# Layers 2 and 3 of an MLP issued half a pair of tiles later, in a fused embedding and interaction kernel

**Trace summary.** One profiled execution on the slowest core, in us unless ns is written; L12 is line 12 of the kernel. 1 busy time (PEld: TensorE's weight loads), 2 busy tenths in 40 slices (PEclk: granted clock), 3 DMA queues, 4 the chain that ended last, 5 costly groups with the idle time before them and its releaser, 6 DMA issues.

```text
span 536.1 us, 9717 instructions
## 1 busy us (share of the span) xinstructions
PE 388.2 (72%) x3968; PEld 350.4 (65%) x3968; DVE 208.2 (39%) x156; ACT 161.3 (30%) x314; POOL 257.3 (48%) x278
## 2 busy tenths in 40 slices
PE   0710667664698669956898768965998768979997
PEld 0700656553587568845887657864987667868886
DVE  5701976501324533450434513433343513446102
ACT  1300442241312343214312332322432332326330
POOL 6773454636445554555355562455645463450000
PEclk9999987877799779985899577997899778989999
DMA  8921561465113143312413153131623131132031
GB/s 231 276 63 28 154 187 31 109 151 142 46 35 82 36 107 101 68 48 62 139 39 74 36 112 84 29 76 44 150 56 76 34 84 44 34 66 52 5 57 27
DMA packets 66211, 43.88 MB, mean 82 GB/s; under 512 B 51697, under 2 KB 56392, under 8 KB 66060
## 3 DMA queue, kind: packets, MB, share of 16 engines
q1 hardware_dynamic: 55924, 25.48, 19.6%
q0 software_dynamic: 8704, 17.84, 12.9%
q10 hardware_dynamic: 1560, 0.24, 0.3%
HBM read 37.78 MB, written 5.76 MB: 81 GB/s over the span
## 4 chain that ended last, share of the span: by engine, by line
PE 53%; another core or an unknown queue 24%; issue 8%; DVE 6%; ACT 5%; DMA 2%; ACTq 1%; SPq 0%; DVEq 0%
PE p_sel L379 24%; PE p_gram L401 9%; PE p_mlp L422 7%; PE p_turn L353 5%; PE p_mlp L459 3%; ACT feats L546 3%; PE p_mlp L416 2%; DVE low L651 2%; DVE p_gram L642 2%; DVE onehot L672 2%; ACT feats L569 2%; DMA prods<-in_table 1%; DMA square<-prods 1%; PE p_mlp L471 1%
## 5 line engine op out<-in xcount | busy, mean ns | idle before, releaser
L325 POOL DMA_INDIRECT rows<-in_table,index x272 | 256.7, 944 | 223.3 <-PE p_turn L353 109.1
L379 PE MATMUL p_sel<-onehot,high 125*128 125x256 f32 x576 | 168.1, 322 | 91.4 <-ACT feats L569 33.6
L672 DVE TENSOR_TENSOR onehot<-ids_all,p_rows 128x2048 fp32r<-128x2048 int32 x72 | 163.2, 2283 | 179.1 <-PE p_sel L379 122.7
L379 PEld LDWEIGHTS p_sel<-onehot,high 125*128 125x128 f32 x576 | 126.0, 219 | 98.7 <-issue 71.4
L379 PE MATMUL p_sel<-onehot,low 125*128 125x256 f32 x576 | 160.8, 309 | 1.6 <-issue 1.0
L379 PEld LDWEIGHTS p_sel<-onehot,low 125*128 125x128 f32 x576 | 126.4, 220 | 2.8 <-issue 2.7
L546 ACT ACTIVATE feats<-p_turn 128x512 f32<-128x512 f32 (+1 forms) x80 | 80.0, 1000 | 80.7 <-PE p_turn L353 42.6
L401 PEld LDWEIGHTS p_gram<-feats 128*54 128x54 f32 x2048 | 74.9, 161 | 44.5 <-issue 36.0
L401 PE MATMUL p_gram<-feats 128*54 128x52 f32 x2048 | 82.9, 245 | 28.3 <-ACT feats L546 13.8
L584 ACT ACTIVATE prods<-p_gram 118x416 f32<-118x416 f32 x64 | 33.2, 519 | 149.4 <-remote 126.5
L569 ACT ACTIVATE feats<-p_sel 128x128 f32<-128x128 f32 x144 | 44.0, 442 | 95.1 <-remote 49.8
(11 more groups left out here) (29 smaller groups left out, 89.8 us busy)
## 6 DMA issues: line engine op xcount, KB each, us to landing
ids_all<-in_ids_t SPq DMA_DIRECT2D x25, 256.0 KB, 4.0
square<-prods SPq DMA_DIRECT2D x62, 87.8 KB
rows<-in_table,index POOLq DMA_INDIRECT x272
prods<-in_table SPq DMA_DIRECT2D x9, 448.0 KB
pairs<-square SPq DMA_DIRECT2D x14, 117.0 KB
ids_all<-in_ids_t SPq DMA_DIRECT2D x1, 1152.0 KB
dense<-in_x_t SPq DMA_DIRECT2D x1, 896.0 KB
ids_all<-in_ids_t SPq DMA_DIRECT2D x6, 128.0 KB
```

Source lines behind the costliest of these rows:

```text
L325: pool.indirect_dma_start(out=rows[a][:, f, :], out_offset=None, in_=tables[f], in_offset=bass.IndirectOffsetOnAxis(ap=index[:, (2 * i + a ...
L379: mm = pe.matmul(p_sel[bank][:, half * PAIR:half * PAIR + PAIR], part[k][0:VP, c, :], hot, start=(c == 0 and part is high), stop=(c == VC ...
L672: nc.vector.tensor_tensor(onehot[k % RING][:, :, :], at, of, ALU.is_equal).then_inc(s_onehot, 1)
```

**Starting point.**

- time, median of 3 runs: 536.09 us (535.41 to 537.47)
- the profiled execution: its own time, and its span: 538.21 us, 536.1 us
- mean granted clock of TensorE: 0.879
- TensorE matmuls busy: 388.2 us (72%)
- GpSimd busy: 257.3 us (48%)
- VectorE busy: 208.2 us (39%)
- ScalarE busy: 161.3 us (30%)
- TensorE in selections, waiting for a copy by ScalarE (L569): 33.6 us, 9 times
- TensorE ahead of layer 3 (L471), idle: 13.3 us, 6 times

**Reference program.**

```python
e = jnp.stack([tbl_0[ids[:, 0]], ..., tbl_25[ids[:, 25]]], axis=1)      # (2048, 26, 128)
combined = jnp.concatenate([dense[:, None, :], e], axis=1)              # (2048, 27, 128)
interactions = jnp.einsum('bfd,bgd->bfg', combined, combined)
z = jnp.concatenate([dense, interactions[:, IU0, IU1]], axis=1)         # upper triangle, 351
h = jnp.concatenate([z, dense], axis=1)                                 # (2048, 607)
h = jnp.maximum(h @ W_top1 + b_top1, 0.0)                               # 512
h = jnp.maximum(h @ W_top2 + b_top2, 0.0)                               # 256
y = h @ W_top3                                                          # 1
```

**Modification.** Layers 2 and 3 of pair i-1 leave the second half of pair i. They are issued in the first half of pair i+1: block 0 of layer 2 behind selection 4, block 1 behind selection 6, and layer 3 behind selection 8. On VectorE `relu2` and `result` move accordingly, and the one-hot of selection 3 of the next pair follows directly on that of selection 2. The last pair's second half keeps the layer 2 of pair 6 where it was. HELD is 4, SEL is 9.

```diff
--- before.py
+++ after.py
@@ -487,6 +487,11 @@
                         gram(i - 1, 1, range(NH * q, NH * q + NH))
                     for k in selections(q, first, second) if not first else ():
                         select(i, k, first, second)
+                        if not (first or second):
+                            if k in (HELD, HELD + 2):
+                                layer2(i - 2, both, ((k - HELD) // 2,))
+                            if k == SEL - 1:
+                                layer3(i - 2, both)
 
                 if second:
                     pe.wait_ge(s_weights, 112)
@@ -503,12 +508,10 @@
                                 select(i + 1, q)
                     if first and q < HELD:
                         select(1, q, second=True)
-                    if q in (2, 3) and not first:
+                    if q in (2, 3) and not (first or last):
+                        select(i + 1, q)
+                    if q in (2, 3) and last:
                         layer2(i - 1, both, (q - 2,))
-                        if not last:
-                            select(i + 1, q)
-                    if q == NQ - 1 and not (first or last):
-                        layer3(i - 1, both)
 
             pe.wait_ge(s_ident, 1)
             pair(0, first=True)
@@ -704,6 +707,11 @@
                 own = slice(0, PAIR)
                 for k in range(HELD, SEL):
                     make_onehot(i, b, k)
+                    if k == SEL - 3 and not second:
+                        relu2(i - 2, own, 0)
+                if not second:
+                    relu2(i - 2, own, 1)
+                    result(i - 2, 2 * (i - 2), own)
                 if not last:
                     make_onehot(i + 1, 1 - b, 0)
                 if second:
@@ -715,11 +723,12 @@
                     relu1(i - 1, own, m)
                     if m % 2 == 1 and not last:
                         make_onehot(i + 1, 1 - b, m // 2 + 1)
-                for m in range(M2):
-                    relu2(i - 1, own, m)
-                    if m == 0 and not last:
-                        make_onehot(i + 1, 1 - b, HELD - 1)
-                result(i - 1, 2 * (i - 1), own)
+                if last:
+                    for m in range(M2):
+                        relu2(i - 1, own, m)
+                    result(i - 1, 2 * (i - 1), own)
+                else:
+                    make_onehot(i + 1, 1 - b, HELD - 1)
 
             for k in range(HELD):
                 make_onehot(1, 1, k)
```

**Estimate beforehand.** TensorE was taken to bound a pair's second half, round trips with ScalarE the first; -4.3 and +4.6 us gave net +0.3 us a pair, +2 us in all: 538 us, between 527 and 548.

**Effect.** New time over old: 1.032, so slower.

The changed kernel takes 552.72 us (median of 10 runs, 547.75 to 556.32) against 535.84 us of the kernel before on the same chips: ratio 1.032, 95% interval 1.028 to 1.036. It is slower by 3.2%, about 17 us. The profiled execution took 553.22 us with a span of 551.0 us, at a mean granted clock of 0.844.

What follows compares the result with a forecast made beforehand.

Steps and rivals of the forecast that it cites:

- the second half would lose 4.3 us a pair: Second half of a pair, said bound by TensorE: -4.8 us dense work, -1.1 wait before layer 3, +1.6 one-hot wait.
- The first half would grow by 4.6 us: First half of a pair: +4.8 us moved work, +1.9 slow clock, +1.0 copy of y, -3.1 waits and slow clock filled.
- The first block of layer 2 was to take 1.9 us more at half clock: First half: the first moved block runs where the clock is about half, 1.9 us more a pair.
- The selections' waits for ScalarE were to shrink by some 11 us: First half: the second block fills some 11 of 33.6 us of selections' waits for ScalarE, 1.8 us a pair.
- The wait for the one-hot of the third selection: Second half: without layer 2's first block as cover, the third selection waits 1.6 us for its one-hot.
- The wait of layer 1 for the copy of y: First half: layer 1 waits for the copy of y behind one group of transpositions, about 1.0 us.

**Why the prediction was wrong.**

The prediction was 538 us, between 527 and 548; the kernel took 552.7, 3.2% more than before.

- **The step that failed: the second half would lose 4.3 us a pair, because TensorE bounds it.** It rested on TensorE being busy 25.8 of 27.7 us there at full clock. The window read for it, 330.3 to 358 us of the kernel before, ends too early: TensorE then stood idle until `gram` at 360.44, 4.34 us after its last work. The half gave up its 4.8 us of layers 2 and 3 and went from 29.1 us on average to 29.6. The main cause of the measured outcome is that this work had been free in its old place and was not free in its new one. Behind the third group of transpositions the second half lasts 12.7 to 12.9 us before and, but for one pair, after. GpSimd issues eight gathers of rows there, one each 1.25 us, and while they land TensorE's signals reach the other engines up to 6.7 us late. With three quarters of layer 2 left out of the kernel before, 2.6 us a pair, these 12.7 us stayed in five of six pairs, while in the last pair, behind which there are no gathers, the same stretch fell from 4.5 to 1.9 us; the kernel took 533.0 us beside 533.3. With no gathers behind the first pair, the stretch fell to 7.9 us in the kernel before and 5.9 us in the changed one, and the half got shorter by the change, 24.3 to 23.4 us.
- **Two errors that partly cancel.** The forecast added 4.6 us in each of six first halves (27.6 us) and took 4.3 us from each of six second halves (25.8 us), for a sum of 2 us. By the traces the six first halves grew by 10.1 us, 4.8 us of it in pair 7, and the six second halves by 2.6 us. That the time came out only 15 us off is in part luck: the sums of both halves were wrong.
- **The reading behind it.** The ends of TensorE's matmuls are modelled, and the forecast has no term for the 4 to 7 us in which work seemed done and its receivers still stood idle. These idle times were real. In the kernel before, ScalarE waited for a transposition and VectorE for layer 3, and they went on at 359.70 and 359.88 us, over 4 us after the ends shown; the trace that the forecast was read from has these rows.
- **The first half would grow by 4.6 us: the size was off, the price was real.** It grew by 1.1 us on average over pairs 2 to 6. Gathers run beside it as well, which may be why; with none behind the first pair it grew by 3.0 us. In pair 7 only one gather runs beside the first half, and there it grew by the whole 4.8 us. Two windows of the kernel before, both halves of pair 7 with the tail (length, then busy us of PE, PEld, DVE, ACT, POOL, granted clock, DMA share, GB/s):

```profile
480.20:498.15 17.95, 16.81 (x226) 16.32 (x227) 10.99 (x5) 11.65 (x28) 0.95 (x1) 0.92 0.22 46
498.15:536.10 37.95, 33.32 (x429) 29.70 (x428) 7.04 (x21) 9.25 (x15) 0.00 (x0) 1.00 0.17 30
```

and of the kernel after:

```profile
489.82:512.53 22.71, 21.57 (x244) 20.36 (x244) 7.18 (x5) 12.13 (x28) 0.95 (x1) 0.87 0.17 36
512.53:551.00 38.47, 34.12 (x436) 30.58 (x436) 7.20 (x22) 9.44 (x15) 0.00 (x0) 0.99 0.17 30
```

- **The terms inside the first half.** The first block of layer 2 was to take 1.9 us more at half clock. Its durations in the six pairs were 1.9 to 3.2 us, 2.4 us more over all six and not 11. The selections' waits for ScalarE were to shrink by some 11 us: they fell from 33.6 to 24.4 us. `gram`'s waits for a copy and for nothing that the profile names rose by more, from 13.8 to 29.5 and from 11.8 to 27.4 us.
- **The wait for the one-hot of the third selection, 1.6 us a pair: seen as forecast, 1.25 to 1.5 us, and without a price.** With the one-hot made 5 us earlier the wait was gone and the kernel took 550.2 us, at a ratio to the kernel before of 1.037 against 1.032, with overlapping intervals. In the kernels without gathers the wait stands in the half that got shorter by only 0.9 us.
- **The wait of layer 1 for the copy of y, 1.0 us: not seen as a wait.** What the new place of layer 3 cost was its own time ahead of the first group of transpositions: the end of the half came later by it, 29.1 to 30.2 us. With layer 3 put behind the third group the half was 29.1 us again, and the kernel took 544.8 us, at a ratio to the kernel before of 1.028 against 1.032, with overlapping intervals.
- **A lower clock as the cause:** the mean granted clock fell from 0.879 to 0.844, yet TensorE's busy time did not rise (388.2 to 385.6 us). The clock went down with the idle stretches: it was 0.86 from 296 to 303 us, where TensorE was busy for 0.05 us, and 0.50 from 303 to 310 us.

Not settled: how the 17 us split over the moved work. In the first half of pair 7 it can be read: of its 4.8 us, leaving out three quarters of layer 2 gave back 2.5 us and moving layer 3 away 1.0 us. In pairs 2 to 6 the scatter of the first halves hides it. Nor do gathers explain the whole loss: with none behind the first pair the change still cost 7.5 us (409.9 to 417.4 us). Why the signals are held while gathered rows land was not tested, and what ends a hold is open: behind the third group it mostly ended with the landings, but with the one-hot made earlier the same stretch took 5.5 to 9.1 us beside the same gathers.

**What to carry to other kernels.**

Before work is moved out of a stretch, find out whether that stretch gets shorter without it: leave the work out and compare the marks of the stretch, since the time of the whole kernel can hide a gain (here the tail took 5.2 us back) as well as scatter by more. A busy TensorE doesn't prove that it sets the end; look at when other engines that wait for its signals start, and choose a window that ends at such a mark. Work that hides behind a longer chain is free where it is and costs its full time where no such chain runs beside it, as in the last pair.

**What the runs showed of the hardware.**

Updates of semaphores by TensorE often came late, by up to 6.7 us in the place shown, while GpSimd's gathers (of 128 rows of 512 bytes) were landing. In the changed kernel the update of a `gram` that ended at 284.11 us came at 287.93, while gathers issued at 282.25 to 286.00 are recorded as landing from 284.44 to 288.46; a selection ended at 286.20 and its update came at 288.09; a layer 1 that ended at 287.94 was seen at 288.18. TensorE itself went on with work that needed no answer. In the kernels without gathers behind the first pair none of TensorE's updates from 180 us on that could be put to an end, some 190, came more than 0.03 us after it, where with gathers at least 75 to 80 of some 215 came over 0.8 us late. Landings, where they are recorded, mostly begin 2.2 us after the start of their gather. The Trainium skill, "DMA: Bandwidth & Descriptors", in the section on why a DMA increments its semaphore by 16, says that for descriptors made by software all 16 engines post an increment. The trace agrees as far as its record goes: 16 landings are recorded for the last of the four gathers above, and 30 for the group, in the time in which TensorE's updates are missing. Whether that is the reason is open.
